# A mixture of experts run on rows sorted by expert, in 23 groups of 256

**Profiler page.** One profiled execution on the slowest core, in us unless ns is written; L12 is line 12 of the kernel. 1 busy time (PEld: TensorE's weight loads), 2 busy tenths in 40 slices (PEclk: granted clock), 3 DMA queues, 4 the chain that ended last, 5 costly groups with the idle time before them and its releaser, 6 DMA issues.

```text
span 2245.1 us, 47093 instructions
## 1 busy us (share of the span) xinstructions
PE 2057.6 (92%) x13206; PEld 1270.0 (57%) x13206; DVE 1678.7 (75%) x2765; ACT 1476.4 (66%) x3375; POOL 1210.9 (54%) x1399
## 2 busy tenths in 40 slices
PE   6899999998999999989999999898999995599888
PEld 2555555555555555655555656565656553366666
DVE  6778787877777878777778787777787872677776
ACT  3677777776767777767777777676776770256554
POOL 1567676766666767666667676666676761000000
PEclk9999999999999999999999999999999997699999
DMA  8577777777777777776777677767676775000000
GB/s 298 139 177 185 175 174 174 177 183 186 178 184 174 172 172 183 178 195 169 187 171 181 164 192 178 192 164 191 164 188 164 192 178 167 0 6 0 5 5 5
DMA packets 152000, 346.06 MB, mean 154 GB/s; under 512 B 38584, under 2 KB 60088, under 8 KB 150720
## 3 DMA queue, kind: packets, MB, share of 16 engines
q1 hardware_dynamic: 151872, 344.92, 62.0%
HBM read 60.34 MB, written 9.70 MB: 31 GB/s over the span
## 4 chain that ended last, share of the span: by engine, by line
PE 59%; DVE 14%; issue 10%; SPq 9%; ACT 4%; DMA 2%; POOL 1%; DVEq 1%; POOLq 0%; ACTq 0%
PE SB L973 15%; PE PVB L986 11%; SPq L317 7%; PE PJ L918 7%; PE PJ L1087 7%; PE SB L1078 4%; DVE MIN L731 4%; PE PJ L922 4%; PE OAC L995 3%; PE PJ L944 3%; PE PJ L936 3%; ACT PR L555 2%; ACT PR L545 2%; DVE Y L715 2%; DVE Z L715 1%
## 5 line engine op out<-in xcount | busy, mean ns | idle before, releaser
L545 ACT ACTIVATE PR<-SB,MIN 128x512 f32<-128x512 f32 x1024 | 695.3, 687 | 462.4 <-DVE MIN L731 461.5
L731 DVE TENSOR_REDUCE MIN<-SB 128x2 f32<-128x1024 f32 x512 | 622.5, 1216 | 314.4 <-PE SB L973 311.7
L426 POOL TENSOR_SCALAR PR<-PR,RC 128x512 f32<-128x512 f32 x770 | 523.7, 693 | 480.7 <-DVE RC L736 480.5
L748 DVE STREAM_TRANSPOSE TR<-PR 128x1024 f32<-128x1024 f32 x514 | 629.7, 1225 | 46.5 <-DMA PT<-TR 34.7
L986 PE MATMUL PVB<-PT,VV 128*64 128x256 f32 x4160 | 510.5, 388 | 24.2 <-DMA PT<-TR 24.1
L986 PEld LDWEIGHTS PVB<-PT,VV 128*64 128x64 f32 x4160 | 280.9, 137 | 231.5 <-issue 122.8
L973 PE MATMUL SB<-KH,QH 64*128 64x512 f32 x1024 | 255.6, 496 | 47.5 <-ACT PR L545 45.9
L918 PE MATMUL PJ<-HTC,WQKV 128*128 128x512 f32 x516 | 257.1, 621 | 13.2 <-DVE F L753 12.4
L973 PEld LDWEIGHTS SB<-KH,QH 64*128 64x128 f32 x1024 | 95.4, 183 | 284.1 <-ACT PR L545 142.5
L570 ACT ACTIVATE PT<-SB,TR 128x512 f32<-128x512 f32 x144 | 101.6, 705 | 163.5 <-PE SB L1078 152.8
L545 ACT ACTIVATION_READ_ACCUMULATOR PR<-SB,MIN 128x1 f32 x1024 | 206.4, 202 | 0.0
(11 more groups left out here) (116 smaller groups left out, 2521.6 us busy)
## 6 DMA issues: line engine op xcount, KB each, us to landing
PT<-TR SPq DMA_DIRECT2D x2064, 128.0 KB, 2.4
KR<-keys_of_positions SPq DMA_DIRECT2D x131, 256.0 KB, 2.7
keys_of_positions<-PT SPq DMA_DIRECT2D x8, 1024.0 KB, 5.6
Y<-H SPq DMA_DIRECT2D x16, 256.0 KB, 2.7
WQKV<-in SPq DMA_DIRECT2D x5, 768.0 KB, 7.6
WQKV<-in SPq DMA_DIRECT2D x5, 576.0 KB, 5.3
TR<-in SPq DMA_DIRECT2D x11, 256.0 KB, 5.4
WO<-in SPq DMA_DIRECT2D x5, 512.0 KB, 5.5
```

The source lines that it names most:

```text
L426: last = nc.gpsimd.tensor_scalar(pr, pr, RC[:, n % 4, h:h + 1], 1.0, ALU.mult, ALU.mult)
L545: nc.scalar.activation(PR[:, n % 4, h, :], SB[n % 2][:, h * 512:h * 512 + 512], ACT.Exp, bias=MIN[:, n % 4, h:h + 1], scale=-1.0, accum_ou ...
L731: v.tensor_reduce(MIN[:, n % 4, :], SB[n % 2][:, :].rearrange("p (h s) -> p h s", h=2), AX_X, ALU.min).then_inc(min_ok, 1)
L748: v.transpose(TR[:, p % 2, :, :, q, :].rearrange("p j a r -> p a j r"), PR[:, n % 4, :, :].rearrange("p h (k j r) -> p (h k) j r", k=KT, r ...
```

**Starting point.**

| what | us |
|---|---|
| median of three runs | 2256.93 |
| the profiled execution, its own time | 2246.93 |
| its span in the profile | 2245.1 |
| TensorE matmul busy in the span | 2057.6 (92%) |
| VectorE busy | 1678.7 (75%) |
| ScalarE busy | 1476.4 (66%) |
| GpSimd busy | 1210.9 (54%) |

**Task.**

```python
# x: (4, 512, 128); E = 8 experts, K = 2, H = 128, F = 512
h = _layernorm(x) * (1 + cb) + sb
xf = h.reshape(-1, 128)
gate_logits = selu(xf @ gate_wi + gate_bi) @ gate_wo + gate_bo
topv, topi = jax.lax.top_k(gate_logits, K)          # over 128 logits; only 0..7 are experts
topv = topv / jnp.sum(topv, axis=-1, keepdims=True)
onehot = (topi[..., None] == jnp.arange(E)).astype(x.dtype)
w = jnp.einsum('nk,nke->ne', topv, onehot)
h = selu(jnp.einsum('nh,ehf->enf', xf, exp_wi) + exp_bi[:, None, :])
out_e = jnp.einsum('enf,efh->enh', h, exp_wo) + exp_bo[:, None, :]
x = x + gb * jnp.einsum('enh,ne->nh', out_e, w)
```

**Modification.** The gate network still runs on all rows, batch by batch. From its two best logits each row gets up to two positions in a table in device memory, sorted by expert, with room for 2048 rows for each of 8 experts. GpSimd scatters each row there with its factors and its own number (260 numbers a row). The table is zeroed beforehand by one store of 1056 rows in each of the 16 attention items. VectorE works out which expert each of 23 groups of 256 rows belongs to. The sync engine reads that into its registers and loads, for each group, one block of weights and biases of both layers and the 256 rows. TensorE turns the rows, runs both layers, and GpSimd adds the results, by an accumulating scatter, to the sums in device memory; these are copied to the output at the end. The host lays the experts' parameters out as one array.

```diff
+    GT = 2 * P
+    CAPACITY = NT * P
+    GROUPS = (2 * NT * P - E) // GT + E
+    RW = 2 * D + 4
...
+        rows_d = nc.dram_tensor("expert_rows", [E * CAPACITY + 2 * GT, RW], F32).ap()
+        sums_d = nc.dram_tensor("sums", [NT * P + GT, D], F32).ap()
...
                     load_kr(l if p + 3 < PAIRS else nl, (p + 3) % PAIRS)
+                    if p == 5:
+                        clear(it)
...
+            def clear(it):
+                n = (E * CAPACITY + 2 * GT) // ITEMS
+                sp.dma_start(rows_d[bass.ds(sp.snap(it * n), n), :].rearrange("r c -> (r c)").rearrange("(p n) -> p n", p=P
+                                                                                                        ).rearrange("p (a n) -> p a n", a=5),
+                             ZERO[:, :].unsqueeze(1).to_broadcast([P, 5, CLEARED // 5])).then_inc(clear_out, 16)
...
-            sp.dma_start(EWI, ewi_d.rearrange("e p f -> p e f")).then_inc(ld_ewo, 16)
-            for e in range(E):
-                sp.dma_start(EWO[:, e], ewo_d[e].rearrange("(a p) d -> p a d", p=P)).then_inc(ld_ewo, 16)
...
+            for i in range(GROUPS):
+                if i >= 3:
+                    sp.wait_ge(ey_ok, i - 2)
+                e = sp.value_load(TABLE[0:1, 0, i:i + 1], min_val=0, max_val=E - 1)
+                sp.dma_start(WT[:, i % 3, :], ew_d[bass.ds(e, 1)].rearrange("o p c -> p (o c)")).then_inc(ld_e[i % 3], 16)
+                at = sp.value_load(TABLE[0:1, 1, i:i + 1], min_val=0, max_val=E * CAPACITY)
+                sp.dma_start(GR[:, i % 4], rows_d[bass.ds(at, GT), :].rearrange("(h p) c -> p h c", p=P)).then_inc(ld_g[i % 4], 16)
+            sp.wait_ge(sum_out, 32 * GROUPS)
+            sp.dma_start(out_d.rearrange("b s d -> (b s) d"), sums_d[0:NT * P, :]).then_inc(st_out, 16)
...
+            for b in range(B):
+                pool.wait_ge(mark_ok, b + 1)
+                pool.wait_ge(row_ok, b + 1)
+                pool.wait_ge(spot_ok, b + 1)
+                for t in range(KT):
+                    for k in range(2):
+                        i = t * 2 + k
+                        pool.indirect_dma_start(
+                            out=rows_d, out_offset=bass.IndirectOffsetOnAxis(ap=SPOTU[:, b, i:i + 1], axis=0),
+                            in_=ROW[b % 2][:, t, k, :], in_offset=None, bounds_check=E * CAPACITY - 1, oob_is_err=False
+                        ).then_inc(rows_out[b % 2], 16)
+                if b + 2 < B:
+                    copies(b + 2)
+            pool.wait_ge(x_out, 32)
+            for i in range(GROUPS):
+                pool.wait_ge(ey_ok, i + 1)
+                if i >= 1:
+                    pool.wait_ge(sum_out, 32 * i)
+                for h in range(2):
+                    pool.indirect_dma_start(
+                        out=sums_d, out_offset=bass.IndirectOffsetOnAxis(ap=DEST[:, i, h:h + 1], axis=0),
+                        in_=OUTR[:, i % 2, h, :], in_offset=None, bounds_check=NT * P + GT - 1, oob_is_err=True,
+                        compute_op=ALU.add).then_inc(sum_out, 16)
...
+            for i in range(GROUPS):
+                for half in range(2):
+                    j = B * FT + 2 * i + half
+                    act.wait_ge(e1_ok, j + 1)
+                    act.wait_ge(eh_ok, j + 1)
+                    for kind, out, signal in ((ACT.Exp, EX, ee_ok), (ACT.Relu, RL, er_ok)):
+                        for c in range(2):
+                            cols = slice(c * GT, (c + 1) * GT)
+                            ins = nc.scalar.activation(out[:, j % 4, cols], FB[j % 4][:, cols], kind,
+                                                       bias=WT[:, i % 3, DF + 2 * half + c:DF + 2 * half + c + 1])
+                        ins.then_inc(signal, 1)
...
+            def products(i):
+
+                out = OUTR[:, i % 2]
+                if i >= 2:
+                    dve.wait_ge(sum_out, 32 * (i - 1))
+                dve.wait_ge(e2_ok, B + i + 1)
...
+            def turned(i):
+
+                bank = (PVB, OAC)[i % 2]
+                pe.wait_ge(ld_g[i % 4], (i // 4 + 1) * 16)
...
+            def hidden(i):
+
+                pe.wait_ge(ld_e[i % 3], (i // 3 + 1) * 16)
+                pe.wait_ge(xt_ok, i + 1)
+                for f in range(FT):
+                    j = B * FT + 2 * i + f // 2
+                    if f % 2 == 0:
+                        pe.wait_ge(er_ok, j + 1)
+                    ins = mm(FB[j % 4][:, f % 2 * GT:(f % 2 + 1) * GT], WT[:, i % 3, f * P:(f + 1) * P],
+                             XT[:, i % 2, :], start=True, stop=True)
...
+            for i in range(GROUPS):
+                if i + 2 < GROUPS:
+                    turned(i + 2)
+                if i + 1 < GROUPS:
+                    hidden(i + 1)
+                second(i)
```

More of the change, by code:

```diff
@@ L11 @@
 U32 = mybir.dt.uint32
+I32 = mybir.dt.int32
 ALU = mybir.AluOpType
@@ L48, in adaln_block @@
     FT = DF // P
-    E = ewi_d.shape[0]
+    E, _, WW = ew_d.shape
     KT = S // P
@@ L167, in adaln_block @@
         RL = F
-        ACC = Z
+        ROW = [at[:, 0:2 * KT * RW].rearrange("p (t k c) -> p t k c", t=KT, k=2) for at in (WQKV, WP)]
+        GR = WQKV[:, 0:8 * RW].rearrange("p (s h c) -> p s h c", s=4, h=2)
+        HIDG = HID.rearrange("p s f n -> p s (f n)")[:, :, 0:FT * GT].rearrange("p s (f n) -> p s f n", f=FT)
+        XT = YT[:, :].rearrange("p (s n) -> p s n", s=2)
+        OUTR = Z[:, :, :].rearrange("p (s h) d -> p s h d", s=2)
         GWI = tr1[:, 0:DF]
@@ L176, in adaln_block, with small @@
         at += D + FT
-        EBI = tr1[:, at:at + E * FT].rearrange("p (e f) -> p e f", e=E)
+        def small(*shape):
+            nonlocal at
+            n = int(np.prod(shape))
+            flat = tr1[:, at:at + n]
+            at += n
+            names = "abcd"[:len(shape)]
+            return flat.rearrange(f"p ({' '.join(names)}) -> p {' '.join(names)}", **dict(zip(names, shape)))
+        BEFORE, ONES = small(P), small(P)
+        HIT, SEEN, MARK = small(2, KT * 2, E), small(2, 2 * KT + 1, E), small(KT * 2, E)
+        RANK, SPOT, SPOTU = small(KT, E), small(KT * 2), small(B, KT * 2).bitcast(U32)
+        BASE, FIRST_BASE, COUNT, ENDS = small(E), small(E), small(E), small(E)
+        STEP, EDGE, UPTO, WORK = small(THRESHOLDS), small(E, THRESHOLDS), small(E, E), small(E, E)
+        NTH, PLACE = small(GROUPS), small(2)
+        PAST, PICK = small(GROUPS, E), small(GROUPS, E)
+        WHO, SINCE, LEFT, FROM = small(GROUPS), small(GROUPS), small(GROUPS), small(GROUPS)
+        REAL, SPARE = small(GROUPS, 2), small(GROUPS, 2)
+        KEEP, TRASH, DEST = (small(GROUPS, 2).bitcast(U32) for n in range(3))
+        TABLE = small(2, GROUPS).bitcast(I32)
+        assert at <= 8 * KT * P
         TOP = sb("TOP", [P, KT, 8])
@@ L189, in adaln_block @@
         FB = [SB[i // 2][:, i % 2 * 512:i % 2 * 512 + 512] for i in range(4)]
-        ld_x, ld_c, ld_k, ld_moe, ld_ewo = (sem(n) for n in ("ld_x", "ld_c", "ld_k", "ld_moe", "ld_ewo"))
+        ld_x, ld_c, ld_k, ld_moe = (sem(n) for n in ("ld_x", "ld_c", "ld_k", "ld_moe"))
         ld_w = [sem(f"w{i}") for i in range(3)]
@@ L216, in adaln_block @@
         yn_ok, ys_ok, h1_ok, zn_ok, zs_ok, h2_ok = (sem(n) for n in ("yn_ok", "ys_ok", "h1_ok", "zn_ok", "zs_ok", "h2_ok"))
-        e1_ok, ee_ok, er_ok, et_ok, eh_ok, e2_ok, ey_ok, fin_ok, st_out = (
-            sem(n) for n in ("e1_ok", "ee_ok", "er_ok", "et_ok", "eh_ok", "e2_ok", "ey_ok", "fin_ok", "st_out"))
+        e1_ok, ee_ok, er_ok, et_ok, eh_ok, e2_ok, ey_ok, st_out = (
+            sem(n) for n in ("e1_ok", "ee_ok", "er_ok", "et_ok", "eh_ok", "e2_ok", "ey_ok", "st_out"))
+        x_ok, const_ok, pj_in, seen_ok, rk_ok, rk_in, row_ok, mark_ok, spot_ok, share_ok = (
+            sem(n) for n in ("x_ok", "const_ok", "pj_in", "seen_ok", "rk_ok", "rk_in", "row_ok", "mark_ok", "spot_ok", "share_ok"))
+        table_ok, xt_ok, sum_out, x_out, clear_out = (sem(n) for n in ("table_ok", "xt_ok", "sum_out", "x_out", "clear_out"))
+        rows_out = [sem(f"rows{i}_out") for i in range(2)]
+        ld_g = [sem(f"g{i}") for i in range(4)]
+        ld_e = [sem(f"e{i}") for i in range(3)]
+        rows_d = nc.dram_tensor("expert_rows", [E * CAPACITY + 2 * GT, RW], F32).ap()
+        sums_d = nc.dram_tensor("sums", [NT * P + GT, D], F32).ap()
         def fills_before(it):
@@ L352, in next_o @@
                 load_o(l)
+            sp.wait_ge(ident_ok, 4)
             with sp.Fori(0, L) as l:
@@ L373, in _ @@
             for dst, src in ((GWI, gwi_d), (GWO, gwo_d.rearrange("(a p) d -> p a d", p=P)), (GBI, gbi_d),
-                             (EBI, ebi_d), (GBO, gbo_d.partition_broadcast(P)),
-                             (EBO, ebo_d.rearrange("e d -> (e d)").partition_broadcast(P).rearrange("p (e d) -> p e d", e=E))):
+                             (GBO, gbo_d.partition_broadcast(P))):
                 sp.dma_start(dst, src).then_inc(ld_moe, 16)
```

(300 more changed lines are left out.)

44 lines of the change are left out of this document (30 added, 14 removed).

**Outcome.** Change in run time: +4.2%.

| | us |
|---|---|
| before, median of four runs | 2256.58 (2241.5 to 2259.95) |
| changed kernel, median of four runs | 2348.84 (2336.26 to 2362.78) |
| ratio, 95% interval | 1.0424 (1.0341 to 1.0507) |
| changed kernel, the profiled execution | 2336.26, span 2334.5 |

What follows compares the result with a forecast made beforehand. TensorE was taken to bound the mixture before. Gate batches, serial steps, groups and final copy make 220 us in place of 311, 91 less; clearing stores add 32: net 59 less, 2198 us, range 2155 to 2260.

Steps and rivals of the forecast that it cites:

- 20 of 36 units: Mixture, TensorE: a unit is 512 rows through gate or one expert, some 7.3 us of TensorE; 20 fall away.
- 112 and 150 us: Mixture before the change: TensorE's time in first and second layer, taken as its bound, some 7.3 us a unit.
- 6 us a group against 3.6 us of matmul, so 138 us: Loop over 23 groups: each a chain with an accumulating scatter that waits for the group before, 138 us in all.
- Gate batches, sorting and first load: Mixture's start: four gate batches with ranks, positions and scatters, 52 us; last scatters, table and first gather, about 20 us.
- The end: After the groups: the final copy to the output and its wait, about 10 us.
- The clearing stores: Attention loop: 16 stores of 1.1 MB in the probabilities' queue, about 2 us an item, 32 us added.
- The other side: Slower case: transfers hold GpSimd 3 us, accumulate lands late; group 10 us, gate batch 25 us; 2338 us; chance 0.15, any form.

**Why the prediction was wrong.**

The main cause: in the loop over the 23 groups no load is hidden. The products of one group (VectorE's last pass over its results) start the load that the next group's products have to wait for, because the rows of group i+2 are turned (transposed by TensorE, copied by VectorE) in front of what is left to do for group i. One group is then one unbroken chain of 13.7 us, of which 6.1 are the load (1.8 us sync engine, 4.3 us landing). Loading the rows one group earlier, and nothing else, brought the spacing of the groups from 12.8 to 6.4 us and the kernel from 2348.8 to 2212.1 us, 0.9805 (0.9743 to 0.9867) of the kernel before. Leaving every load alone and turning the rows behind the products instead brought it to 6.7 us and 2215.4 us in one run. Leaving out 69% of the loaded bytes, with the order kept, brought only 11.1 us and 2315.0 us, also one run. So the order makes the loss, not the bytes.

Point by point:

- The matmuls. The prediction said that 20 of 36 units of TensorE's work fall away and that this is the gain to be had. The work did fall: the two layers' 273 us before (the forecast's 112 and 150 us leave out the gate's first layer, 10.8 us) became 137 us for the groups and 35 us for the gate. A group's matmuls took 6.0 us in place of the 3.6 forecast, at a lower granted clock. The time of the mixture rose all the same, from 310.7 to 397.4 us, since TensorE no longer bounded it.
- The group. The step that failed: "I estimate 6 us a group against 3.6 us of matmul, so 138 us". The sentence before it named the chain of a group, loads, transposes, passes and scatter, but only the scatter was priced, as if all else overlapped from group to group. In its place the traces show one chain of 13.7 us from load to load: 6.1 for the load, 0.7 for turning, 3.4 for the first layer, 2.4 for the passes and 1.0 for the products. The 23 groups took 300.5 us, 13.1 each. The price of the scatter was nearly right: 6.0 to 6.1 us from one group's to the next at the end, and 6.7 to 6.9 us in the run with the rows turned last, where the scatters set the pace in the end. In the changed kernel they were just not the limit. Whether the loads overlap could have been read from the diff, by following which wait of the sync engine comes before a group's rows and what stands behind those rows in TensorE's and VectorE's order.
- Gate batches, sorting and first load: 72 us forecast, 79.7 measured to the first read of the table and 88 to the landing of the first rows. From 1968.5 us on, 48 us long, the chain that ended last lies on GpSimd: the 32 row scatters with their landings, and the copies between them.
- The end: 10 us forecast, 17.3 measured: the scatters of two groups, which wait for each other, and a copy of 1 MB that lands 5.7 us after its issue.
- The clearing stores: 32 us forecast. The traces show 2.7 us (the mixture's first tile at 1937.07 in place of 1934.37 us), and TensorE's wait for the moves rose from 24.1 to 26.5 us. A store lands 6.3 us after issue, and the moves of the probabilities still land after 2.4 us, as before. No run measured the stores alone, and the start of the group loop differed by up to 15.5 us between kernels with the same attention loop, so the small cost is read from one pair of traces and not more sharply than that.
- The other side was given as 2338 us, near the 2349 measured, but by transfers that hold GpSimd for 3 us each. They held it for 0.98 us (rows) and 1.55 us (accumulating), and GpSimd spent 227 us waiting for VectorE. The number was near for a reason that did not happen.

The clock made it worse. In the group loop TensorE waited some 7 us for rows before each burst of matmuls and the granted clock was 0.63 over the loop, between its levels of 1.2 and 2.4 GHz, where the mixture before had 0.94. The first layer took 3.43 us, against 1.73 at the full clock; with the transposes some 2 of the 13.7 us. No run changed the clock alone. The Trainium skill, page "TensorE: Matmul & The Clock Gate", section "HAM oscillation — how this bites in real kernels", describes a loop of this kind, a short burst of matmuls and then a wait for the next load, that starts at the low clock in every round. The trace agrees: the granted clock was 0.50 while the first layer of a group ran, 0.63 over the whole loop, and 0.87 once the rows came earlier.

**What to carry to other kernels.**

Count a ring of buffers by its dependences, not by its slots: follow one load from the event that allows it to the first instruction that needs it, and look at what stands behind that instruction in the same engine's order. If the event that allows the next load is behind it too, the slots hide nothing, and the period is the sum of the chain. A stage that is cut into small groups should be priced twice, by its slowest single step and by that ring, and the larger one is the forecast; here they were 6 us (the scatter) and 13.7 us. Once the ring is opened, the slowest step comes next: the kernel with the rows turned last ended at the pace of its scatters, 6.7 to 6.9 us a group.

**What the runs showed of the hardware.**

An accumulating scatter of 128 rows of 512 bytes held GpSimd for 1.55 us and landed 4.0 us after issue (3.2 to 5.1); a plain scatter of 128 rows of 1,040 bytes, twice the bytes, held it for 0.98 us and landed in 2.1 us. The Trainium skill, page "DMA: Bandwidth & Descriptors", section "Anatomy of one DMA — SWDGE (gpsimd) path", gives about 2 us and the bytes by 436 GB/s for a transfer issued by GpSimd, an estimate of 2.3 us for the plain one, where the trace's 2.1 us agree, and 2.2 us for the accumulating one, where the measured 4.0 us differ and decide.

A load of 260 KB that follows a load of 578 KB on the same queue by 1.1 us landed in 4.2 us, and in 2.8 us where the larger one was left out. An expert's number read into a register, with the arithmetic on it and the issue, put 0.73 us between the event and the first load, and 1.83 us between it and the second.
